# Routing stage of a language-model tower: projection, residual and normalization one sequence ahead of the shared expert, projection bias on TensorE, four row buffers

**Trace summary.** The page is one execution under the profiler, slowest core; times in us unless marked ns, Lnnn a source line. Parts: engine busy times, 40 slices in busy tenths (PEclk is TensorE's granted clock), DMA queues, the critical chain, the costliest instruction groups (busy, mean ns, idle before and its releaser), DMA issues. The chain is left out here.

```text
span 3318.0 us, 57789 instructions
## 1 busy us (share of the span) xinstructions
PE 2656.5 (80%) x17422; PEld 1236.4 (37%) x17429; DVE 2287.1 (69%) x4399; ACT 1645.4 (50%) x2897; POOL 1256.1 (38%) x1900
## 2 busy tenths in 40 slices
PE   3767755999999999999779999999999994553551
PEld 1333321444444444444224444444444442332330
DVE  5999955777777777778267777777777762664224
ACT  2545531565656565656515656656566564441110
POOL 4354423333434333433133333333333332356562
PEclk8888875999999999999869999999999997776675
DMA  1500001001010011110011011010110100000436
GB/s 53 187 6 13 6 5 59 26 34 46 20 51 32 30 49 35 35 44 16 3 58 40 21 49 38 32 49 22 48 40 21 49 11 7 19 15 10 111 94 169
DMA packets 138047, 137.41 MB, mean 41 GB/s; under 512 B 39611, under 2 KB 104153, under 8 KB 137728
## 3 DMA queue, kind: packets, MB, share of 16 engines
q1 hardware_dynamic: 127488, 122.28, 11.3%
q0 software_dynamic: 10240, 11.25, 1.1%
HBM read 79.44 MB, written 63.05 MB: 43 GB/s over the span
## 5 line engine op out<-in xcount | busy, mean ns | idle before, releaser
L1243 ACT ACTIVATE s_pt<-s_scoreT 128x512 f32<-128x512 f32 x2048 | 1110.9, 596 | 748.6 <-PE s_scoreT L1354 596.1
L997 DVE TENSOR_REDUCE s_mg<-s_score 128x32 f32<-128x1024 f32 x1024 | 1243.2, 1223 | 263.7 <-PE s_score L1316 232.6
L1361 PE MATMUL s_psV<-s_pt,s_v_aug 128*64 128x512 f32 x4096 | 1069.7, 596 | 1.3 <-ACT s_oT L1227 0.9
L1316 PE MATMUL s_score<-s_ka,s_qa 96*64 96x512 bf16 x4096 | 651.1, 394 | 53.5 <-DMA s_qa<-parts_dram 32.4
L1354 PE MATMUL s_scoreT<-s_qa,s_ka 99*64 99x512 bf16 x4096 | 650.9, 384 | 49.4 <-ACT s_pt L1243 38.2
L1354 PEld LDWEIGHTS s_scoreT<-s_qa,s_ka 99*64 99x64 bf16 x4096 | 239.7, 109 | 601.5 <-ACT s_pt L1243 407.2
L898 POOL TENSOR_TENSOR s_mg<-s_mg,s_mx 128x512 f32<-128x512 f32 x64 | 67.0, 1047 | 1012.9 <-DVE s_mx L1004 1012.9
L1361 PEld LDWEIGHTS s_psV<-s_pt,s_v_aug 128*64 128x64 f32 x4096 | 301.0, 136 | 174.3 <-ACT s_oT L1227 22.2
L1316 PEld LDWEIGHTS s_score<-s_ka,s_qa 96*64 96x64 bf16 x4096 | 246.6, 111 | 269.3 <-DVE s_mg L997 70.9
L1611 POOL DMA_INDIRECT slot_x<-s_rows,s_slot_b x128 | 126.5, 988 | 124.2 <-DVE s_slot_b L1719 84.9
L891 POOL TENSOR_TENSOR s_mg<-s_mg 128x256 f32<-128x256 f32 (+4 forms) x320 | 126.3, 395 | 68.9 <-issue 16.6
(11 more groups left out here) (267 smaller groups left out, 3262.6 us busy)
## 6 DMA issues: line engine op xcount, KB each, us to landing
parts_dram<-s_parts SPq DMA_DIRECT2D x32, 768.0 KB, 3.3
s_ka<-parts_dram SPq DMA_DIRECT2D x128, 96.0 KB
s_qa<-parts_dram SPq DMA_DIRECT2D x128, 96.0 KB
slot_x<-s_empty SPq DMA_DIRECT2D x16, 516.0 KB
s_xe<-slot_x SPq DMA_DIRECT2D x32, 258.0 KB
pair_y<-s_empty SPq DMA_DIRECT2D x16, 512.0 KB
s_ka<-parts_dram SPq DMA_DIRECT2D x128, 64.0 KB
s_qa<-parts_dram SPq DMA_DIRECT2D x128, 64.0 KB
```

The lines of the kernel that those rows point to most:

```text
L997: dve.tensor_reduce(mg[s % 2][:, i, :], score[:, i % 2, :, :].rearrange("p b n -> p (b n)").rearrange("p (g n) -> p g n", g=GROUPS), AX.X, ...
L1243: act.activation(pt[:, h, i % 2, :], scoreT[:, h, :], ACT.Exp, scale=SCALE).then_inc(exp_done, 1)
L1316: last = pe.matmul(score[c * TILE:(c + 1) * TILE, i % 2, half, :], qa[r][0:KROWS, h, bass.ts(2 * t + c, TILE)], ka[r][0:KROWS, h, bass.ts( ...
L1361: last = pe.matmul(psV[h * VW:(h + 1) * VW, :], v_aug[p][:, t, h, :], pt[:, h, i % 2, :], start=(t == 0), stop=(t == TPB - 1))
```

**Old kernel.**

- time, median of 3: 3314.2 us (3312.66 to 3316.63)
- the profiled execution, own time: 3319.79 us
- its span: 3318.0 us
- mean granted TensorE clock: 0.891
- PE / DVE / ACT / POOL busy: 2656.5 / 2287.1 / 1645.4 / 1256.1 us
- routing stage: from about 2800 to 3074 us of the span

**Computes.**

```python
h = h + (attn_out @ w_out + b_out)
xf = layernorm(h)
scores = sigmoid(xf @ gate_w.T)                  # 64 experts
top_scores, top_idx = top_k(scores, 2)           # normalized, times 2.5
pos = rank of each (token, choice) pair among all pairs of its expert, in order of token
buf[top_idx, pos] = xf                           # 256 slots per expert, the rest dropped
y = (silu(buf @ w1) * (buf @ w3)) @ w2           # per expert
shared = silu(xf @ sw1) * (xf @ sw3) @ sw2
h = h + shared + routed                          # routed: weighted sum of the two y rows
```

**Change tried.**

- TensorE adds the bias to the projection in PSUM: it multiplies the identity by the bias, broadcast over a half of the columns, and then accumulates the projection. GpSimd's additions go.
- Step f now holds the residual, statistics and normalization of sequence f+1 beside the transposition, logits and shared expert of f and the routing of f-1. Sequence 0 is normalized, and sequence 1 projected, before the first step. The projection is for f+2, the staging copy for f+3.
- VectorE clamps first, then takes the residual of f+1, scores and choice of f-1, the scale of f+1, the shared expert of f, the slots of f-1.
- Two new semaphores: TensorE transposes into psT after VectorE's last addition from it (`out_done`), and writes the first shared product into psA after the residual has read it (`summed_up`); the wide product into psC now goes first.
- The rows and slots lie in rings of four.

```diff
-    ROUNDS = 3
+    ROUNDS = 4
@@ GpSimd
-                for f in range(BATCH):
-                    pool.tensor_tensor(H_tok[:, bass.ts(f, TPB), :], H_tok[:, bass.ts(f, TPB), :],
-                                       b_out[:, :].rearrange("p (o c) -> p o c", o=1).broadcast_to([P, TPB, D]),
-                                       ALU.add).then_inc(biased, 1)
@@ VectorE
-                    dve.wait_ge(biased, f + 1)
                     dve.wait_ge(projected, f + 1)
-                    dve.tensor_tensor(h, h, psA[:, :], ALU.add)
+                    dve.tensor_tensor(h, h, psA[:, :], ALU.add).then_inc(summed_up, 1)
...
-                    dve.tensor_tensor(h, h, psT[:, :], ALU.add)
+                    dve.tensor_tensor(h, h, psT[:, :], ALU.add).then_inc(out_done, 1)
...
                 def step(f, b):
-                    if f is not None:
-                        front_residual(f)
+                    ahead = f is not None and f < BATCH - 1
                     if b is not None:
                         route_clamp(b)
-                    if f is not None:
-                        front_scale(f)
+                    if ahead:
+                        front_residual(f + 1)
                     if b is not None:
                         route_scores(b)
                         route_choose(b)
+                    if ahead:
+                        front_scale(f + 1)
                     if f is not None:
                         front_shared(f)
...
+                front_residual(0)
+                front_scale(0)
                 side_by_side(step)
@@ ScalarE
+                def spread(f):
+                    act.wait_ge(var_ready, f + 1)
+                    act.activation(std[:, :], std[:, :], ACT.Sqrt).then_inc(std_ready, 1)
+
+                def normalize(f):
+                    wait_sent(act, f)
+                    act.wait_ge(scale_ready, f + 1)
+                    for j in range(TPB):
+                        last = act.activation(rows[f % ROUNDS][0][:, j, 0:D], H_tok[:, f * TPB + j, :], ACT.Identity,
+                                              bias=nmr[:, j:j + 1], scale=rs[:, j:j + 1])
+                    last.then_inc(xf_ready, 1)
+
+                def double(f):
+                    i = f % ROUNDS
+                    act.wait_ge(xf_ready, f + 1)
+                    act.activation(rows[i][1][:, :, 0:D], rows[i][0][:, :, 0:D], ACT.Copy).then_inc(rows_ready, 1)
+
                 def step(f, b):
                     if f is not None:
-                        act.wait_ge(var_ready, f + 1)
-                        act.activation(std[:, :], std[:, :], ACT.Sqrt).then_inc(std_ready, 1)
+                        act.wait_ge(xf_turned, f + 1)
+                        act.activation(xfT[:, :], psT[:, :], ACT.Copy).then_inc(xf_copied, 1)
                     if b is not None:
                         act.wait_ge(clamped, b + 1)
                         act.activation(score[:, :, :], score[:, :, :], ACT.Exp, scale=-1.0).then_inc(gate_exp, 1)
                     if f is not None:
...
+                        if f < BATCH - 1:
+                            spread(f + 1)
                         act.wait_ge(shared_in, f + 1)
                         act.activation(sg[:, :], psA[:, :], ACT.Sigmoid).then_inc(shared_sig, 1)
-                        if more:
-                            copy_a(f + 1)
-                        act.activation(rows[i][1][:, :, 0:D], rows[i][0][:, :, 0:D], ACT.Copy).then_inc(rows_ready, 1)
+                        if f < BATCH - 2:
+                            copy_a(f + 2)
+                        if f < BATCH - 1:
+                            normalize(f + 1)
+                        if f < BATCH - 3:
+                            stage(f + 3)
+                        if f < BATCH - 1:
+                            double(f + 1)
 
                 stage(0)
                 copy_a(0)
+                stage(1)
+                spread(0)
+                copy_a(1)
+                normalize(0)
+                stage(2)
+                double(0)
                 side_by_side(step)
@@ TensorE
                 def project(f):
                     pe.wait_ge(a_copied, f + 1)
-                    by_token(psA, aT, w_out[:, :], D).then_inc(projected, 1)
+                    for h in range(2):
+                        pe.matmul(psA[:, bass.ts(h, HALF)], ident[:, :],
+                                  b_out[:, :].rearrange("p (o c) -> p o c", o=1).broadcast_to([P, HALF // D, D]),
+                                  start=True, stop=False)
+                    for j in range(TPB):
+                        last = pe.matmul(psA[:, bass.ts(j, D)], aT[:, bass.ts(j, P)], w_out[:, :], start=False,
+                                         stop=j % (HALF // D) == HALF // D - 1)
+                    last.then_inc(projected, 1)
...
                     if f is not None:
                         pe.wait_ge(xf_ready, f + 1)
+                        if f > 0:
+                            pe.wait_ge(out_done, f)
                         turn(psT, rows[f % ROUNDS][0][:, :, 0:D]).then_inc(xf_turned, 1)
                         pe.wait_ge(xf_copied, f + 1)
-                        wide(psA, w_s1[:, :], xfT)
-                        wide(psC, w_s3[:, :], xfT).then_inc(shared_in, 1)
+                        wide(psC, w_s3[:, :], xfT)
+                        if f < BATCH - 1:
+                            pe.wait_ge(summed_up, f + 2)
+                        wide(psA, w_s1[:, :], xfT).then_inc(shared_in, 1)
+                        if f > 0:
+                            pe.wait_ge(clamped, f)
                         by_token(ps_logits, xfT, w_gate[:, :], EXPERTS).then_inc(logits, 1)
-                        if f < BATCH - 1:
-                            turn_a(f + 1)
+                        if f < BATCH - 2:
+                            turn_a(f + 2)
                     if b is not None:
                         rank(b)
                     if f is not None:
                         pe.wait_ge(shared_g, f + 1)
-                        if f < BATCH - 1:
-                            pe.wait_ge(a_copied, f + 2)
+                        if f < BATCH - 2:
+                            pe.wait_ge(a_copied, f + 3)
                         by_token(psT, gT, w_s2[:, :], D).then_inc(shared_out, 1)
-                        if f < BATCH - 1:
-                            project(f + 1)
+                        if f < BATCH - 2:
+                            project(f + 2)
 
                 turn_a(0)
                 project(0)
+                turn_a(1)
+                pe.wait_ge(summed_up, 1)
+                project(1)
                 side_by_side(step)
```

More of the change, by code:

```diff
@@ L1536, in stage_route @@
         tri_ready = sem("tri_ready")
-        biased = sem("biased")
         staged = sem("staged")
@@ L1541, in stage_route @@
         projected = sem("projected")
+        summed_up = sem("summed_up")
+        out_done = sem("out_done")
         var_ready = sem("var_ready")
@@ L1757, in step @@
                     if f is not None:
[L1758 to L1764, removed]
-                        if more:
-                            stage(f + 1)
-                        act.wait_ge(xf_turned, f + 1)
-                        act.activation(xfT[:, :], psT[:, :], ACT.Copy).then_inc(xf_copied, 1)
+                        if f < BATCH - 1:
+                            spread(f + 1)
                         act.wait_ge(shared_in, f + 1)
                         act.activation(sg[:, :], psA[:, :], ACT.Sigmoid).then_inc(shared_sig, 1)
-                        if more:
-                            copy_a(f + 1)
-                        act.activation(rows[i][1][:, :, 0:D], rows[i][0][:, :, 0:D], ACT.Copy).then_inc(rows_ready, 1)
+                        if f < BATCH - 2:
[6 more added lines that the diff above has]
+                            double(f + 1)
                 stage(0)
                 copy_a(0)
+                stage(1)
[4 more added lines that the diff above has]
+                double(0)
                 side_by_side(step)
```

**Forecast.** The prediction took GpSimd's sends, paced by VectorE's slots, to end the routing stage, with GpSimd itself the limit afterwards. 23.8 us gained in pace less 2 us for later first slots gave 21.8 us less: 3293 us, between 3286 and 3302.

**After the run.** Change in run time: -0.93%.

| | before | after |
|---|---|---|
| time, median of 4 | 3315.4 us (3312.7 to 3323.1) | 3286.05 us (3283.4 to 3288.3) |
| ratio, 95% interval | | 0.9907 (0.9889 to 0.9926) |
| profiled execution / its span | 3319.8 / 3318.0 us | 3283.4 / 3281.6 us |
| mean granted TensorE clock | 0.891 | 0.899 |

The account below looks back on a forecast made before the run.

Parts of the forecast that it names:

- The limit before: Routing stage: GpSimd's sends end it, but for the first seven sequences VectorE's slots limit, 27.5 us a sequence.
- The limit after: Routing stage: GpSimd becomes the limit at 23.5 us a sequence, with VectorE at some 21 us.
- The gain in the pace: From GpSimd's first issue: 7 x 23.5 + 20.1 = 184.8 us in place of 208.6, 23.8 us less.
- The first send: Start of the sends: first slots estimated 2 us later, prologue costs being mostly given back by choosing beside the chain.
- The prologue: Before the first shared expert: bias passes, up to 3.8 us a sequence, and a second sequence's projection are not covered.
- The first step: Choosing experts beside the shared expert's chain gives back most of the prologue's added cost, leaving first slots 2 us later.
- The bias on TensorE: Bias moved off GpSimd, idle 43.92 us before its first issue: gains nothing there; TensorE's cost covered in steady state.
- The fourth buffer: Row buffers: a fourth adds no work and keeps the sends from holding up the early normalization.
- The rival, issues stretched by a busier VectorE: GpSimd's sends: every issue at 1.68 us instead of about 1.28, 51 us more, 3344 us; slower given 0.04.

**Why the direction and the cause were right and the size was too small.**

The kernel went from 3315.4 to 3286.05 us, and the gain lies in the routing stage, which ends when GpSimd has sent the rows of the last sequence to their slots. The main cause: VectorE had the slots of a sequence ready every 27.5 us, because residual, normalization, transposition, wide products of the shared expert, sigmoid, its products on VectorE and the final addition of one sequence ran as a loop over the engines. With the residual and normalization done one sequence ahead, and the projection with them, the slots come every 20 us, faster than GpSimd can send (23.4 us a sequence), and GpSimd waits for slots no more after the first. The stretch from the first to the last send fell from 207.6 to 183.0 us, 24.6 of the 33.0 us that the stage lost between the two traces. The other 8.4 us are an earlier first send.

- **The limit before** (GpSimd's sends, paced by the slots, end the stage): right. In the trace before, GpSimd idled 6.4 to 7.2 us a sequence ahead of its sends, where it idles 2.7 us when the slots are there; after, it waited long for the first slots only.
- **The limit after** (GpSimd's own 23.5 us a sequence, VectorE at some 21 us): right. Measured 23.4 us. With half the sends left out of the changed kernel the slots set the pace, at 20.6 us in the middle of the stage, and the time of the one run fell to 3252.0 us.
- **The gain in the pace**, forecast at 23.8 us (7 x 23.5 + 20.1 is 184.6 with the figures as written, 184.8 with 23.53 and 20.13): right, 24.6 us measured. That it is not just VectorE's idle time ahead of the sigmoid put to use was shown by the kernel before with the slots moved ahead of the shared expert's products: that wait fell from some 7 to 1.4 us and the pace stayed at 27.5 us. In that kernel the rank, which the slots need, delays the wide products by 2.3 us; without this the pace is 25.2 us by estimate, still above that of the sends.
- **The first send, forecast 2 us later: this step failed.** It came 8.4 us earlier, and that makes 10.4 of the 11.2 us by which the sum was short of the traces (21.8 us forecast, 33.0 in the stage; the medians differ by 29.4). The time, 3286.05 us, lies at the lower end of the range of 3286 to 3302 us, and the ratio of 0.9907 on 3314.2 us gives 3283.4 us, below it. Two terms were in that step:
  - The prologue (the work ahead of the first step) was charged with the second projection and with the bias products. It cost nothing. VectorE's final addition of sequence 0 starts 32.35 us into the stage before (which begins at 2799.88) and 32.04 us after (2796.28). In these rows, before and then after, each ends with that addition and the first slots, and TensorE's transposition of the first rows shows why:

```profile
2817.08 1.97 PE L1786 MATMUL s_psT<-ident,s_rows 128*128 128x128 f32 x8 [10.34 <-ACT s_rows L1762]
...
2832.23 1.22 DVE L1655 TENSOR_TENSOR H_tok<-H_tok,s_psT 128x1024 f32<-128x1024 f32 x1 [2.27 <-PE s_psT L1796]
...
2861.38 0.17 DVE L1719 SCALAR_TENSOR_TENSOR s_slot_b<-s_keep,s_pos 128x16 int32<-128x16 f32 x1
```

```profile
2810.03 3.75 PE L1823 MATMUL s_psA<-s_b_out,ident 128*128 128x512 f32 x4 [4.49 <-ACT s_aT L1746]
...
2813.57 3.18 PE L1827 MATMUL s_psA<-s_w_out,s_aT 128*128 128x128 f32 x16
...
2816.59 1.04 PE L1803 MATMUL s_psT<-ident,s_rows 128*128 128x128 f32 x8
...
2818.74 1.98 PE L1808 MATMUL s_psC<-s_xfT,s_w_s 128*128 128x512 f32 x4 [1.11 <-ACT s_xfT L1768]
...
2820.57 1.88 PE L1808 MATMUL s_psA<-s_xfT,s_w_s 128*128 128x512 f32 x4
...
2828.32 1.22 DVE L1650 TENSOR_TENSOR H_tok<-H_tok,s_psT 128x1024 f32<-128x1024 f32 x1 [2.23 <-PE s_psT L1813]
...
2849.35 0.18 DVE L1714 SCALAR_TENSOR_TENSOR s_slot_b<-s_keep,s_pos 128x16 int32<-128x16 f32 x1
```

    Before, TensorE stood idle for over 10 us there. The second projection, 6.7 us, lies in that hole and overruns it by 3.1 us (the transposition starts 20.3 us into the stage in place of 17.2). The overrun comes back at once: the transposition takes 1.04 in place of 1.97 us, and the two wide products, from the start of the first to the end of the second, 3.7 in place of 6.2 us, 3.4 us less in all. The granted clock of the stretches below is the higher one there too.
  - The first step was credited with less than it gives. From that addition to the first slots VectorE took 29.15 us before and 21.03 us after: 8.1 us, where before it waited 7.43 us for the sigmoid and 0.64 us for the projection. The kernel before with the slots moved ahead of the shared expert's products (and the rank they need ahead of the wide products) has 20.9 us there and its first send at 54.1 us, like the changed kernel's 54.2. So the first slots are early because they no longer stand behind a wait for the sigmoid, and moving them gave this part too, without any step ahead.
- **The bias on TensorE** (off the path, gains nothing): right. Alone on the kernel before it gave a ratio of 1.000 (0.9991 to 1.0010). With the bias given back to GpSimd the changed kernel took 3286.6 in place of 3286.05 us, with the first send 2.5 us earlier and the last at the same 237.2 us.
- **The fourth buffer** (keeps the sends from holding up the early normalization): true, and worth nothing in the time. With three buffers ScalarE waits 45.2 us for landings, up to 11.0 us at once, where it has no such wait with four; the kernel takes 3286.0 us all the same, for the slots were ahead of the sends.
- **The rival, issues stretched by a busier VectorE** (3344 us): did not happen. The mean send takes 985 ns after and 988 ns before.

The stretches of 20 us from the start of the stage; the columns after the length are busy time and instructions of PE, PEld, DVE, ACT and POOL, then the granted clock, DMA share and GB/s. The last of each is one long stretch from the middle of the stage. First before, then after:

```profile
2799.90:2819.90 20.00, 7.70 (x32) 6.60 (x32) 6.35 (x20) 7.46 (x13) 18.67 (x10) 0.50 0.00 0
2819.90:2839.90 20.00, 12.61 (x64) 8.75 (x64) 8.21 (x24) 7.62 (x9) 0.00 (x0) 0.84 0.00 0
...
2839.90:2939.90 100.00, 58.00 (x288) 40.50 (x292) 64.10 (x240) 46.77 (x69) 48.54 (x54) 0.72 0.07 23
```

```profile
2796.30:2816.30 20.00, 14.40 (x54) 9.87 (x55) 4.05 (x20) 9.34 (x15) 0.22 (x2) 0.67 0.00 0
2816.30:2836.30 20.00, 16.57 (x95) 11.73 (x94) 12.69 (x44) 13.08 (x19) 0.00 (x0) 1.00 0.00 1
...
2836.30:2936.30 100.00, 77.08 (x420) 56.79 (x418) 88.90 (x322) 59.82 (x86) 60.15 (x66) 0.90 0.08 25
```

With 14.4 us of work in the first 20 in place of 7.7, TensorE has the full 2.4 GHz through the next 20 (1.00), where it had a mix of both levels before (0.84). The Trainium skill, page "TensorE: Matmul & The Clock Gate", section "Part 1: The HAM clock gate", says that the throttled state is the default and that activity releases it; the two traces agree. How many of the 3.4 us of shorter products would be missing at the first send without that clock is not shown: in the kernel before with the bias on TensorE and three pairs of wide products that nobody reads added behind the first projection, TensorE still stood idle for 2.88 us, and the first wide product took 3.78 us again.

The clock may have a part in the pace too, and no run separates it. In the middle of the stage TensorE was granted 0.72 of full speed before and 0.90 after. From the start of a transposition to the end of the second wide product it took 8.74 us in one round before and 5.85 us in one after, 2.9 us less for the same instructions. An estimate of the loop before with these shorter products is 27.5 - 2.9 = 24.6 us a sequence, still over the 23.4 us of the sends; so the higher clock may have carried some of the way to the new limit, but by this estimate would not have reached it alone.

**What to carry to other kernels.**

When stages run side by side in one loop, ask of each idle time whether it sits in the loop that sets the pace or only ahead of one result: here moving the slots into the idle time shifted them by 8.5 us once, and taking residual and normalization out of the loop changed every round. Before charging a prologue with added work, look up what its engine waits for there, and for how long. And with the pace gained, find the next limit first: here it is GpSimd, with 16 sends 1.28 us apart and some 3 us more between two sequences, and neither the fourth buffer nor the place of the bias changed the time.

**What the runs showed of the hardware.**

- While GpSimd added the bias in the kernel before (18.5 us in one piece), two of VectorE's instructions of 8 elements a partition took 0.91 and 1.74 us in place of 0.17. A reciprocal between them took its usual 0.20 us. The Trainium skill, page "SBUF — State Buffer", section "Who interferes with whom", says that VectorE shares a pair of ports with GpSimd; that an instruction of VectorE with two inputs in SBUF contends with one of GpSimd that reads SBUF, and so does one in a mode that uses two ports; and that in such a mode the one that comes second waits for the whole instruction of the first. The trace agrees: the longer delay, 1.6 us, is that of the instruction with two inputs, and no delay is longer than one of GpSimd's additions, 2.3 us.
- The same section of the Trainium skill says that a software DMA that seems stalled by VectorE is one for which GpSimd did not get the ports to write its descriptors. No run here shows it to a degree that counts: VectorE was busy 88.9 of 100 us in the middle of the changed kernel's stage, where it had been 64.1 before, and the mean send took 985 ns where it had taken 988, with the slowest at 1.40 us in both.
- The same code ahead of the routing stage ended at 2796.3 us in one execution and at 2807.2 in another, over the traces of eight kernels. That spread is a third of the 33.0 us that the stage lost, so changes inside a stage are better read from the start of the stage than from the spans. What causes it was not looked into.
